# G from two 64-row halves in two PSUM banks, with block operands laid out by DMA

## The diff under test

G is made from two halves of 64 rows (U_HALVES), each of 4 samples by 16 d, so that there are 16 groups of two matmuls, 160 columns each; half u goes to PSUM bank u, and two groups of both halves (G_AT_ONCE) are made before ScalarE empties the two banks with one instruction each. The block operands of a whole chunk stand in one tile, whose zeros and mask column are set once; x0 is written to DRAM from a copy in (d, field) order, and eight DMAs a chunk lay it onto the diagonals. The transposes to `xb`, their eviction and GpSimd's `make_block` are gone. SyncE's steps are unrolled, the two X2 quarters' writes are each split in two, and the small dense operands of the MLP move to partitions 64 to 79 of x0's tile.

```diff
-    SAMPLES_PER_G = P // D
-    G_GROUPS = P // SAMPLES_PER_G
+    U_HALVES = 2
+    U_ROWS = P // U_HALVES
+    SAMPLES_PER_G = U_ROWS // D
+    G_GROUPS = U_ROWS // SAMPLES_PER_G
+    G_COLS = SAMPLES_PER_G * GCOLS
+    G_AT_ONCE = 2
+    G_ROUNDS = G_GROUPS // G_AT_ONCE
+    MATMULS_PER_ROUND = G_AT_ONCE * U_HALVES
 ...
# SyncE
-                    sp.dma_start(x2_dram[n * q:n * (q + 1), :, :].rearrange("d b h -> b d h"),
-                                 x2_s[:, x:x + n, :]).then_inc(x2_out[q % 2], 16)
+                    for u in range(U_HALVES):
+                        sp.dma_start(x2_dram[u, n * q:n * (q + 1), :, :, :].rearrange("d v g h -> (v g) d h"),
+                                     x2_s[U_ROWS * u:U_ROWS * (u + 1), x:x + n, :]).then_inc(x2_out[q % 2], 16)
 ...
+                def x0_write():
+                    after(sp, e_cur_ready, c + 1)
+                    after(sp, blocks_in, 16 * U_HALVES * SAMPLES_PER_G * c)
+                    sp.dma_start(x0_dram, e_cur).then_inc(x0_out, 16)
+
+                def blocks_back():
+                    after(sp, x0_out, 16 * c)
+                    after(sp, g_ps, U_HALVES * G_GROUPS * (c - 1))
+                    for u in range(U_HALVES):
+                        for v in range(SAMPLES_PER_G):
+                            b = U_ROWS * u + G_GROUPS * v
+                            sp.dma_start(
+                                blocks[U_ROWS * u + v:U_ROWS * (u + 1):SAMPLES_PER_G, :, v, 0:FIELDS],
+                                x0_dram[b:b + G_GROUPS, :, :].rearrange("g d f -> d g f")).then_inc(blocks_in, 16)
 ...
                         if previous and i == X2_LAST_AFTER:        # after pair tile 9
                             x2_back()
+                            blocks_back()
+                        if i == X0_AFTER:                          # after pair tile 11
+                            x0_write()
-            steps(sp, step)
+            steps(sp, step, unrolled=True)
# GpSimd
-                def make_block(g):
 ...
-                    if previous and BLOCK_FIRST <= d < BLOCK_FIRST + G_GROUPS // 2:
-                        for i in range(2):
-                            make_block(2 * (d - BLOCK_FIRST) + i)
# ScalarE
-                        nc.scalar.activation(e_cur[:, :, :], e_mid[:, 0:FIELDS, :], ACT.Copy).then_inc(e_cur_ready, 1)
+                        after(act, x0_out, 16 * c)
+                        nc.scalar.activation(e_cur, e_mid[:, 0:FIELDS, :].rearrange("p f d -> p d f"),
+                                             ACT.Copy).then_inc(e_cur_ready, 1)
 ...
-                    for g in (r, r + 1):
-                        after(act, g_ps, G_GROUPS * chunk + g + 1)
-                        after(act, y_ps, chunk)
+                    after(act, g_ps, MATMULS_PER_ROUND * (G_ROUNDS * chunk + r + 1))
+                    after(act, y_ps, chunk)
+                    for u in range(U_HALVES):
+                        to = g_t[:, :, U_ROWS * u:U_ROWS * (u + 1)].rearrange("p j (v g) -> p j v g", g=G_GROUPS)
                         nc.scalar.activation(
-                            g_t[:, :, g::G_GROUPS],
-                            side[:, g % 2, 0:SAMPLES_PER_G * GCOLS].rearrange("p (b j) -> p j b", j=GCOLS),
+                            to[:, :, :, G_AT_ONCE * r:G_AT_ONCE * (r + 1)],
+                            side[:, u, 0:G_AT_ONCE * G_COLS].rearrange("p (g v j) -> p j v g", j=GCOLS,
+                                                                       v=SAMPLES_PER_G),
                             ACT.Copy).then_inc(g_ready, 1)
 ...
-                    if layer1 and e in XB_SLICES:
-                        n = G_GROUPS // 2
-                        q = XB_SLICES.index(e)
-                        after(act, xb_ps, 2 * c + q + 1)
-                        after(act, block_made, G_GROUPS * (c - 1))
-                        nc.scalar.activation(xb[odd][:, n * q:n * (q + 1), :], side[:, 1, 0:n * FIELDS],
-                                             ACT.Copy).then_inc(xb_ready, 1)
# TensorE
-                    if layer1 and d in XB_SLICES and g == XB_AT:
-                        q = XB_SLICES.index(d)
-                        n = G_GROUPS // 2
-                        for i in range(n):
-                            r = q * n + i
-                            last = nc.tensor.transpose(side[:, 1, i * FIELDS:(i + 1) * FIELDS],
-                                                       x0_t[0:FIELDS, r::G_GROUPS],
-                                                       ident[0:FIELDS, 0:FIELDS])
-                        last.then_inc(xb_ps, 1)
 ...
                     if previous and G_FIRST <= d and g in TWO_AT:
-                        r = 2 * (d - G_FIRST) + TWO_AT.index(g)
+                        r = d - G_FIRST
+                        i = TWO_AT.index(g)
 ...
-                        n = G_GROUPS * (c - 1) + r
-                        after(pe, block_made, n + 1)
-                        if r >= 2:
-                            after(pe, g_ready, n - 1)
-                        nc.tensor.matmul(side[:, r % 2, 0:SAMPLES_PER_G * GCOLS], x2_r[:, r, :],
-                                         blocks[:, r % BLOCK_SLOTS, :, :].rearrange("p b j -> p (b j)"),
-                                         start=True, stop=True).then_inc(g_ps, 1)
+                            after(pe, blocks_in, 16 * U_HALVES * SAMPLES_PER_G * c)
+                            pe.wait_ge(own_made, 3)
+                        if r and i == 0:
+                            after(pe, g_ready, U_HALVES * (G_ROUNDS * (c - 1) + r))
+                        n = G_AT_ONCE * r + i
+                        for u in range(U_HALVES):
+                            p = slice(U_ROWS * u, U_ROWS * (u + 1))
+                            nc.tensor.matmul(side[:, u, G_COLS * i:G_COLS * (i + 1)], x2_r[p, n, :],
+                                             blocks[p, n, :, :].rearrange("p v j -> p (v j)"),
+                                             start=True, stop=True).then_inc(g_ps, 1)
```

More of the change, by code:

```diff
@@ L112, in build_tower @@
     X2_WRITES = {13: 0, 2: 1, 6: 2}
-    X2_LAST_AFTER = 9
+    X2_LAST_AFTER, X0_AFTER = 9, 11
     X2_SLOTS = 8
@@ L130, in build_tower @@
         v_lo = sb("v_lo", [PER_TILE * FIELDS, PAIR_TILES, H], f32r)
-        wtop1 = sb("wtop1", [P, 4, M1])
+        wtop1 = sb("wtop1", [P, 3, M1])
         wtop2 = sb("wtop2", [P, M1 // P, M2])
@@ L148, in build_tower @@
         e_mid = e_both[:, 0:WRAPPED, :]
-        e_cur = e_both[:, WRAPPED:WRAPPED + FIELDS, :]
-        x0_t = sb("x0_t", [WRAPPED, COLS])
+        e_cur = e_both[:, WRAPPED:WRAPPED + FIELDS, :].rearrange("p f d -> p (f d)").rearrange(
+            "p (d f) -> p d f", f=FIELDS)
+        x0_wide = sb("x0_wide", [P, COLS])
+        x0_t = x0_wide[0:WRAPPED, :]
+        dense_rows = slice(DENSE_AT, DENSE_AT + DENSE)
+        wdense = x0_wide[dense_rows, 0:M1]
+        dense_t = x0_wide[dense_rows, M1:M1 + P]
         x0_rep = sb("x0_rep", [PER_TILE * FIELDS, HALF])
@@ L159, in build_tower @@
         x2_r = sb("x2_r", [P, G_GROUPS, H])
-        xb = [sb(f"xb{i}", [P, G_GROUPS, FIELDS]) for i in range(2)]
-        blocks = sb("blocks", [P, BLOCK_SLOTS, SAMPLES_PER_G, GCOLS])
+        blocks = sb("blocks", [P, G_GROUPS, SAMPLES_PER_G, GCOLS])
         g_t = sb("g_t", [P, GCOLS, P])
@@ L238, in term, with scale_of @@
             return terms[:, d % 2, :, t, :]
+        def scale_of(j, d):
+            return e_mid[:, j, d:d + 1] if d < CUR_FROM else e_cur[:, d, j:j + 1]
         def after(eng, semaphore, count):
@@ L243, in after, with steps @@
                 eng.wait_ge(semaphore, count)
-        def steps(eng, step):
+        def steps(eng, step, unrolled=False):
             step(-1, 1, layer1=False, following=True, previous=False, mlp=False, gathers=True)
@@ L248, in steps @@
             step(1, 1, layer1=True, following=True, previous=True, mlp=False, gathers=True)
-            with eng.Fori(2, CHUNKS - 3, 2) as c:
-                step(c, 0, layer1=True, following=True, previous=True, mlp=True, gathers=True)
-                step(c + 1, 1, layer1=True, following=True, previous=True, mlp=True, gathers=True)
+            if unrolled:
+                for c in range(2, CHUNKS - 2):
+                    step(c, c % 2, layer1=True, following=True, previous=True, mlp=True, gathers=True)
+            else:
+                with eng.Fori(2, CHUNKS - 3, 2) as c:
+                    step(c, 0, layer1=True, following=True, previous=True, mlp=True, gathers=True)
+                    step(c + 1, 1, layer1=True, following=True, previous=True, mlp=True, gathers=True)
             step(CHUNKS - 2, 0, layer1=True, following=True, previous=True, mlp=True, gathers=False)
@@ L358, in _ @@
             for i in range(2):
-                sp.wait_ge(x2_out[i], 32 * CHUNKS)
+                sp.wait_ge(x2_out[i], 64 * CHUNKS)
+            sp.wait_ge(x0_out, 16 * CHUNKS)
         @block.gpsimd
@@ L627, in _ @@
```

(21 more changed lines are left out.)

63 lines of the change are left out of this document (21 added, 42 removed).

## What the kernel has to compute

```python
# e: [1024, 39, 16] float32, gathered rows of 39 tables; three CIN layers, then an MLP
def _cin_layer(X0, Xi, W, b):
    H = W.shape[0]
    F0_, Fi = (X0.shape[1], Xi.shape[1])
    Wr = W.reshape(H, F0_, Fi)
    return jnp.einsum('hjk,bjd,bkd->bhd', Wr, X0, Xi) + b[None, :, None]

X0 = e; Xi = X0; res = []
for W, b in ((W0, b0), (W1, b1), (W2, b2)):        # 128 outputs each
    Xi = _cin_layer(X0, Xi, W, b)
    res.append(Xi.sum(axis=2))
h = jnp.concatenate([jnp.concatenate(res, axis=1), dense_ctx], axis=1)
h = jnp.maximum(h @ W_top1 + b_top1, 0.0)           # 400 -> 512
h = jnp.maximum(h @ W_top2 + b_top2, 0.0)           # 512 -> 256
y = h @ W_top3                                      # 256 -> 1
```

## Where the time went without the edit

| | |
|---|---|
| median of 3 runs | 1529.04 us (1519.68 to 1529.08) |
| profiled execution, its own time | 1522.98 us |
| span of its profile | 1521.2 us, granted TensorE clock 0.956 |
| busy over the span | PE 1337.9 (88%), DVE 1081.8 (71%), ACT 1075.1 (71%), POOL 890.2 (59%) |
| 640 to 820 us, about one chunk | PE 166.75, DVE 132.08, ACT 134.86, POOL 115.88 of 180; DMA share 0.23 |
| 1440 to 1521 us, the last two steps | PE 62.86, DVE 22.98, ACT 33.56, POOL 13.13 of 81 |
| chain that ended last | PE 47%, issue 16%, POOL 14%, DVE 13%, ACT 3%; POOL blocks L418 2% |
| DMA packets | 53451, 87.27 MB; under 512 B 15136 |

### Its profile

The page is one execution under the profiler, slowest core; times in us unless marked ns, Lnnn a source line. Parts: engine busy times, 40 slices in busy tenths (PEclk is TensorE's granted clock), DMA queues, the critical chain, the costliest instruction groups (busy, mean ns, idle before and its releaser), DMA issues.

```text
span 1521.2 us, 23612 instructions
## 1 busy us (share of the span) xinstructions
PE 1337.9 (88%) x6157; PEld 1064.8 (70%) x6157; DVE 1081.8 (71%) x2678; ACT 1075.1 (71%) x3372; POOL 890.2 (59%) x663
## 2 busy tenths in 40 slices
PE   2249979999999899998989989998999999998986
PEld 2127757777778677776768767786778878786774
DVE  2036878888876788677876788767886788678940
ACT  1226767787876788676876688677886789677842
POOL 6375747676776567665766658764876446431111
PEclk8568989999999999999999999999999999999999
DMA  4243122312222122312222022311223022310010
GB/s 135 70 103 78 31 62 54 100 44 61 55 70 68 21 74 65 80 30 51 54 67 76 19 72 48 96 43 41 55 62 86 19 71 63 89 30 8 8 36 0
DMA packets 53451, 87.27 MB, mean 57 GB/s; under 512 B 15136, under 2 KB 37152, under 8 KB 52032
## 3 DMA queue, kind: packets, MB, share of 16 engines
q1 hardware_dynamic: 43172, 82.64, 20.3%
q0 software_dynamic: 9984, 2.58, 1.8%
q10 hardware_dynamic: 156, 0.48, 0.1%
HBM read 18.47 MB, written 8.39 MB: 18 GB/s over the span
## 4 chain that ended last, share of the span: by engine, by line
PE 47%; issue 16%; POOL 14%; DVE 13%; ACT 3%; DMA 3%; another core or an unknown queue 2%; SPq 1%; POOLq 0%; DVEq 0%; ACTq 0%
PE ring L924 10%; PE ring L926 9%; PE ring L925 9%; POOL pairs L396 6%; DVE terms L751 6%; DVE x_s L706 5%; PE side L822 5%; POOL pairs_lo L407 4%; PE l_ps L809 3%; PE side L848 2%; PE l_ps L811 2%; PE l_ps L810 2%; POOL blocks L418 2%; POOL e_in L364 2%
## 5 line engine op out<-in xcount | busy, mean ns | idle before, releaser
L594 ACT ACTIVATE terms<-ring,e_both 128x128 f32<-128x128 f32 x2944 | 841.1, 394 | 292.0 <-PE ring L926 251.1
L751 DVE SCALAR_TENSOR_TENSOR terms<-ring,e_both,terms 128x128 f32<-128x128 f32 x1792 | 508.6, 344 | 195.5 <-PE ring L926 184.6
L924 PE MATMUL ring<-w_hi,x_hi 128*128 128x512 f32 (+1 forms) x1280 | 555.6, 434 | 75.1 <-DVE terms L751 45.8
L926 PE MATMUL ring<-w_hi,x_lo 128*128 128x512 f32 (+1 forms) x1280 | 504.2, 394 | 0.0
L925 PE MATMUL ring<-w_lo,x_hi 128*128 128x512 f32 (+1 forms) x1280 | 501.9, 392 | 0.0
L706 DVE TENSOR_REDUCE x_s<-terms 128x32 f32<-128x800 f32 x512 | 489.4, 977 | 0.2
L364 POOL DMA_INDIRECT e_in<-in_tbl,idx x312 | 303.3, 972 | 109.8 <-issue 78.0
L924 PEld LDWEIGHTS ring<-w_hi,x_hi 128*128 128x128 f32 x1280 | 245.0, 191 | 172.0 <-DVE terms L751 73.9
L407 POOL TENSOR_TENSOR pairs_lo<-pairs,pairs_hi 117x1024 fp32r<-117x1024 f32 (+1 forms) x104 | 250.0, 2404 | 178.2 <-ACT pairs_hi L497 163.9
L396 POOL TENSOR_TENSOR pairs<-x_rep,pairs 117x1024 f32<-117x1024 f32 (+1 forms) x104 | 250.2, 2406 | 139.2 <-DMA pairs<-x_t 139.2
L926 PEld LDWEIGHTS ring<-w_hi,x_lo 128*128 128x128 f32 x1280 | 243.7, 190 | 51.5
(11 more groups left out here) (64 smaller groups left out, 632.0 us busy)
## 6 DMA issues: line engine op xcount, KB each, us to landing
pairs<-x_t SPq DMA_DIRECT2D x312, 156.0 KB
x_scratch<-x_s SPq DMA_DIRECT2D x32, 256.0 KB
x_r<-x_scratch SPq DMA_DIRECT2D x8, 1024.0 KB, 6.0
x_rep<-x_t SPq DMA_DIRECT2D x45, 156.0 KB
g_t<-in_L_rec_W SPq DMA_DIRECT2D x2, 2496.0 KB, 8.6
e_in<-in_tbl,idx POOLq DMA_INDIRECT x312
x_r<-x_t SPq DMA_DIRECT2D x8, 156.0 KB
wtop<-in_W_top SPq DMA_DIRECT2D x1, 768.0 KB
```

The source lines that it names most:

```text
L594: last = nc.scalar.activation(term(d, ACT_BEFORE[d][g] + i), twos(ring[:, (GROUPS * d + g) % RING, i * H:(i + 1) * H]), ACT.Copy, scale=e_ ...
L751: nc.vector.scalar_tensor_tensor(out=acc, in0=y, scalar=e_of[:, j, d:d + 1], in1=acc, op0=ALU.mult, op1=ALU.add).then_inc(dve_unit, 1)
L924: nc.tensor.matmul(acc, x1_hi[:, x], w1_hi[:, w], start=True, stop=False)
L926: nc.tensor.matmul(acc, x1_lo[:, x], w1_hi[:, w], start=False, stop=True).then_inc(y_group, 1)
```

## A guess before measuring

TensorE was taken to bound the steady part, busy 166.75 of 180 us. The profiled 1522.98 us, less 18 gained in the loop, plus 9 for the longer last step, gave 1514 us, range 1492 to 1538.

## Measured

Change in run time: +0.7%.

The changed kernel takes 1532.99 us (median of 16, 1528.94 to 1537.45), the kernel before on the same chip 1522.78 us (median of 16): ratio 1.007, 95% interval 1.0052 to 1.0088. That is slower by 0.7% where 1514 us and, most likely, "faster" had been predicted; the time lies inside the stated range of 1492 to 1538, but on the other side of the kernel before. In a later call, where the kernel before took 1526.47 us, it was 1532.97 us and the ratio 1.0037 (1.0021 to 1.0053).

The account below looks back on a forecast made before the run.

Parts of the forecast that it names:

- faster: Whole kernel: over 1% faster, chance 0.47; within 1%, 0.36; over 1% slower, 0.17.
- GpSimd's relief: Block products leaving GpSimd: 11.4 us a chunk less work, blocks charged 2% of the chain, some 5 us counted as real.
- half of 30 us given back: Gains in the loop: half of 30 us may be lost again, as ScalarE and VectorE fill the ring's other side; 18 entered.
- The transposes: Removing 16 transposes a chunk from TensorE: 2.1 us busy, perhaps 1.3 us net a chunk, 10 us over eight.
- The overlap of halves: G matmuls in the loop: half-row passes overlap, 0.40 in place of 0.53 us, 2.1 us a chunk, 15 over seven.
- The last step: G after the loop: both banks filled, then both emptied, about 2.8 us in place of 1.67, eight times, 9 us longer.
- The block loads: Block operands' DMA: 2,048 short packets a chunk ride in idle DMA time, early in the chunk; larger SyncE program costs nothing.
- strongest argument for the other side: SyncE's queue: eight block loads delay pair loads, 4 us a chunk; with longer tail and no overlap, 1550 us.

## Review

### Why the prediction was wrong

**The main cause.** The change takes the block products off GpSimd. Two of them had stood between six and five gathers of table rows. Without them eleven gathers run in a row, and during that row VectorE and ScalarE stand still for up to 7 us: TensorE's report of a finished group reaches them up to 8 us after the modelled end of its passes (707.19 for 699.16), and they go on as it comes. Slices 6 to 8 of a chunk then take 37.6 us in place of 34.3, and 36.5 in place of 30.0 in chunk 1, 20 us over five chunks. A pause of 1.8 us of useless products between the gathers brings the changed kernel from slower than the kernel before (ratio 1.007, in a later call 1.0037) to faster (0.9943), and moving just these two products behind the gathers in the kernel before makes that one 2.2% slower. What the removed work gave, the joined gathers took back.

**The step that failed** is the prediction's use of GpSimd's relief: "GpSimd loses 11.4 us a chunk; the page charges its blocks 2% of the chain, some 5 us of which I count as real". Its busy time fell by 89.5 us as told, but in slices 6 to 8 the effect had the other sign. The products were judged by their own duration and by who waited for them, not by what they kept apart in the instruction stream. The trace before had the sign of it: chunk 0 of the kernel before makes no blocks, and its slice 6 took 16.9 us, against 11.1 in chunk 1, with the same eleven gathers. The sum had a slip besides: half of 30 us given back leaves 15, and 18 was entered; with 15 the forecast would have been 1517.

**The transposes** were priced at 1.3 us net a chunk; slices 0 and 1, where they stood, became 3.0 us shorter (27.4 to 24.4). This is the change's real gain, some 18 us over the six later chunks, and the term was less than half of it. TensorE's timeline of the kernel before, one side slot with W2 passes alone and one with eight transposes behind them:

```profile
632.07 0.40 PE L926 MATMUL ring<-w_hi,x_lo 128*128 128x512 f32 x1
632.31 0.60 PE L822 MATMUL side<-g_t,w_t 128*128 128x128 f32 x4
...
632.98 0.39 PE L925 MATMUL ring<-w_lo,x_hi 128*128 128x512 f32 x1
...
635.05 0.40 PE L926 MATMUL ring<-w_hi,x_lo 128*128 128x512 f32 x1
635.28 0.60 PE L822 MATMUL side<-g_t,w_t 128*128 128x128 f32 x4
635.82 1.07 PE L831 MATMUL side<-ident,x_t 39*128 39x39 f32 x8
...
637.16 0.39 PE L925 MATMUL ring<-w_lo,x_hi 128*128 128x512 f32 x1
```

The second distance, 2.11 us, less the first, 0.91, is 1.2 us for eight transposes, so 2.4 for sixteen: more than their busy time of 2.1, where I had written 1.3. What the other 0.6 us of the 3.0 are, no run shows.

**The overlap of halves** was expected to bring a group from 0.53 to 0.40 us. The passes do overlap, but a group holds the stream for 0.67 us, and with full rows and the same columns, everything else left alone, 0.55. What differs in the trace is the weight loads at the border between half-row and full-row work, which are no longer under the passes. The term was to gain 2.1 us a chunk and costs 0.12 us on each of 16 groups, 1.9 us a chunk. Slices 9 to 15 still came out 1.1 us shorter than before, so that 3 us a chunk came back there. They are seen in slices 11, 12, 14 and 15: in the kernel before these took 0.7 to 1.0 us longer in chunks 1 to 5 than in chunk 6, which has no gathers there (9.95 against 9.26), in the changed kernel they hardly differ (9.55 against 9.55). That points to GpSimd's relief, gathers without block products beside them; no run isolated it. The Trainium skill, "TensorE: Matmul & The Clock Gate", section "Part 3: Packing small matmuls — row/col tiling", says that a weight load overlaps matmuls in flight only where its row group differs. The trace agrees at the border alone: the full-array load behind the half-row passes starts at 773.84, 0.17 us after its engine fell idle, and no longer under the passes. Between two full-row passes it does not agree, and there the measurement decides: the load for the next pass runs under the pass before it, on the same rows.

```profile
772.58 0.40 PE L927 MATMUL ring<-w_hi,x_hi 128*128 128x512 f32 x1
772.59 0.19 PEld L928 LDWEIGHTS ring<-w_lo,x_hi 128*128 128x128 f32 x1
```

**The last step** was told rightly in kind: both banks filled, then both emptied. It was 6 us longer, not 9. Evictions now take 470 ns in place of 785, so a round is 2.33 us and not 2.8 (1.67 before), or 4 us more from the first G matmul to W2; the other 2 us are the W2 matmuls behind them, which took 11.03 us in place of 8.97. They began at a granted clock of 0.50 (1.2 GHz), to which it had fallen during rounds in which TensorE paused 0.89 us each and was busy 3.2 of 5 us; the kernel before had 1.00 there. The prediction had no term for the clock, so that its 9 us came near in part by luck. Waiting for each bank by itself won back 4 us, though not the clock.

**The block loads** were said to ride in idle DMA time. The packets did; the issuing did not. Eight issues take SyncE 5.2 us ahead of the next pair loads, and in chunk 1, the one chunk that has block loads but no MLP yet (its slices 2 to 5 took 36.2 us before, those of later chunks 42.5), slices 2 to 5 lose 5 to 7 us, of which moving the loads won back about 4. The prediction's strongest argument for the other side had named this queue, at 4 us a chunk: right as a mechanism, but seen in one chunk of seven and not the main cause.

**Left open** is why TensorE's reports, or its writes, come late beside a long row of gathers. The Trainium skill, "SBUF — State Buffer", section "SBUF: two separate sides", has only the port pair shared by VectorE and GpSimd contend and says that ScalarE never waits on anyone there. The trace does not contradict it: ScalarE's stop of 4.57 us was a wait for TensorE's report of a group whose passes end at 699.16, not one at a port, and VectorE's of 6.99 us likewise. Whether the number of gathers or the time without a pause counts wasn't tried either.

### What to carry to other kernels

An operation on a lightly loaded engine can be worth its place as a spacer, here 1.4 us between two rows of gathers: before removing one, look at what becomes adjacent in that engine's stream, and compare a stage of the trace that already runs without it (here chunk 0). Half-row matmuls pay among themselves (eight took 1.44 us where eight full-row ones took 2.50, both at 1.2 GHz); wedged between full-row matmuls, a group cost more than with full rows (0.67 against 0.55 us). Follow a removal by the length of each stage, not by busy sums: here a gain of 18 us and losses of 20, 7 and 6 hid in a difference of 10. And where an engine stands still with its input seemingly written, look when the semaphore that it waits on was raised: the engine that stops need not be the one that is late.

### What the runs showed that was not expected

- Beside eleven gathers in a row, one every 1.25 us, TensorE's reports of finished work come late from about 5 us after the first, by up to 8 us, while those of VectorE, ScalarE and GpSimd come on time. With six gathers, a pause of 1.8 us, and five, slices 6 to 8 are six microseconds shorter (31.5 against 37.7). The gathers of slices 0 to 4, issued in threes, show no stop of that size: these slices take the same within 0.2 us in chunks 5 and 7, and chunk 7 has no gathers.
- The kernel before itself took 1509 us in one call and 1523 and 1526 in two others. Its slice 6 took between 13.3 and 14.8 us within one execution, so part of its spread may lie in the same stall.
- An eviction of the same 128x320 elements from PSUM fell from 785 to 470 ns when its output went from single elements, 16 apart, to pairs side by side; the order in which it reads PSUM changed with it, and the two were not told apart.
